# Local attention on one Trainium2 core: the neighbouring window's values, evicted by ACT in place of copied by POOL

## The chip, the cores and the metric

The kernel runs on 1 core of one Trainium2 chip. The metric is the device time of one execution in microseconds (us).

## The reference

The input is 8 sequences of 256 rows with 128 channels. First comes a block of linear attention (16 heads of 8 channels, exponential features) with a layer norm around it, then a block of two transformer layers. Each of these layers is a local attention and a gated feed-forward. The change is in the local attention:

```python
q, k, v = (to_heads(q), to_heads(k), to_heads(v))   # 8 heads of 64
q = l2norm(q) * qs
k = l2norm(k) * ksc
q, k = rotary_xpos(q, k)
# windows of 64 rows; each query sees its own window and the one before
bk, bv = (look_around(bk), look_around(bv))
sim = jnp.einsum('bhwid,bhwjd->bhwij', bq, bk)
sim = jnp.where(mask, -jnp.finfo(sim.dtype).max, sim)
attn = jax.nn.softmax(sim, axis=-1)
out = jnp.einsum('bhwij,bhwjd->bhwid', attn, bv)
```

## The kernel before

All rows stand as 16 items of 128 rows (`TILES`), two items per sequence (`UPS`), and everything stays on the core. An item holds two windows of 64 rows. Each engine has a program of its own, written out by hand, and waits on semaphores that count items; m = l * 16 + i is the count of item i in layer l.

The order of the work of a layer is that of `b_step(k)`, which each engine has with its own parts, for k from 0 to 19. In step k PE turns the input of item k, computes the scores of item k - 2, projects the queries of item k, sums the weighted values of item k - 3 (`b_weighted`, L1350), projects the output of item k - 4, projects the keys of item k and then the values of item k - 1 (`b_values`, L1287, into bank[0]), turns the rotated queries and keys of item k - 1 (`b_turned`, L1299), turns the first half of the softmax weights of item k - 2, turns the output of item k - 3 (`b_out_turn`, L1365, into bank[0] as well) and turns the second half of the weights.

ACT evicts PE's results from PSUM to SBUF in the same order: the shifted input hT, the turned weights, the turned output, the squares for the norms (L632, L636), the exponentials (L661), the values (`b_values`, L639), the turned keys b_kT and queries b_qT. DVE multiplies by the rotation tables, takes the maximum of the scores (b_mx, L982), adds the two rotation parts, scales them by the inverse norm into b_qk_rot (`b_normalised`, L968), normalises the output b_o and sums the squares (b_ss, L959). POOL computes the inverse norms from b_ss by a power and a minimum (`head_norms`, L463).

The matmul of the weighted values takes 128 keys on the partitions, in the order in which the items hold them. For the queries of an item's second window both windows of keys lie in the same item, so b_v serves as it is. For the first window, the upper 64 partitions must hold the last window of the item before. This is b_vb: POOL's `values_beside` (L471) makes it in SBUF, with two additions of zero (L477), one for each half of the partitions. The upper half comes from the other of b_v's two slots.

Three semaphores tie this together. ACT raises v_sb after it has evicted b_v. POOL waits for v_sb, and raises vb_sb by one after each half. PE's `b_weighted` waits for vb_sb (L1353), and so does ACT before it overwrites b_v with the next item (L643). Apart from that, bank[0] is shared: PE's `b_out_turn` for item i waits until the values of item i + 2 have left the bank (v_sb, L1368), since they were projected into it in the same step.

At the start, between two inverse norms of the linear attention, POOL fills b_v and b_vb with ones (L442), whose last column gives the softmax sums.

Of the kernel before, what the change touches and what calls it, by code (L numbers as in the profile page):

```python
# [17 lines left out]
P = 128  # L18
# [8 lines left out]
UPS = SEQ // P  # L27
# [61 lines left out]
def build(nc, x, Wqkv, bqkv, Wout, bout, omega, nodes, weights, wqkv, q_scale, k_scale, wo, ln_g, ln_b,  # L89
          w1, b1, w2, b2, c_rot_cos, c_rot_sin, c_masks, c_ident, c_causal, c_owner, c_node, out):  # L90
    with ExitStack() as ctx:
# [72 lines left out]
        b_kT = sb("b_kT", [P, HP, 2 * UPS, WIN])  # L164

        b_v = sb("b_v", [P, UPS, HEADS, VCOL])
        b_vb = sb("b_vb", [P, UPS, HEADS, VCOL])
        b_mx = sb("b_mx", [P, HEADS])
        b_p = sb("b_p", [P, HEADS, KEYS])
        b_pT = sb("b_pT", [P, HEADS, P])  # L170
# [93 lines left out]
        sqk_sb = sem("sqk_sb")  # L264
        v_ps = sem("v_ps")
        v_sb = sem("v_sb")
        vb_sb = sem("vb_sb")
        rot_ready = sem("rot_ready")
        qT_ps = sem("qT_ps")
        kT_ps = sem("kT_ps")  # L270
# [113 lines left out]
        @block.gpsimd  # L384
        def _(pool):
            G = nc.gpsimd
            for i, value in enumerate((-0.5, 0.5, EPS, 0.0)):
                G.memset(power[:, i:i + 1], value)
            pool.drain()

            def inverse_root(out, x):

                shape = list(out.shape)
                G.tensor_tensor(x, x, power[:, 2:3].broadcast_to(shape), ALU.add)
                pool.drain()  # L395
                return G.tensor_tensor(out, x, power[:, 0:1].broadcast_to(shape), ALU.pow)  # L396

            def copied(out, x, b):
                if isinstance(b, int):

                    return G.tensor_tensor(out, x, power[:, 3:4].unsqueeze(2).broadcast_to(list(out.shape)), ALU.add)
                return G.tensor_copy(out, x)

            def inverse_norm(out, x):

                G.tensor_tensor(out, x, power[:, 0:1].broadcast_to(list(out.shape)), ALU.pow)  # L406
                pool.drain()  # L407
                return G.tensor_scalar(out, out, 1e12, None, ALU.min)  # L408


            def a_rstds(i, g):
                pool.wait_ge(a_var[i], g + 1)
                at = i * (1 + g % 2)
                inverse_root(rstd[:, at], st2[:, at, :, 1]).then_inc(a_rstd[i], 1)

            def a_head_norms(b):
                pool.wait_ge(a_ss_ready, b + 1)
                inverse_norm(a_rn[:, b % 2], a_ss[:, b % 2]).then_inc(a_rn_ready, 1)

            def x_rstds(i, tiles):  # L420
                pool.wait_ge(x_var, i + 1)
                inverse_root(x_rstd[:, tiles], x_st2[:, tiles, 1]).then_inc(x_rstd_ready, 1)


            pool.wait_ge(root_in, 1)
            G.tensor_tensor(quad_t[:, 4], quad_t[:, 3], power[:, 1:2].broadcast_to([P, A_R]),
                            ALU.pow).then_inc(root_ready, 1)

            x_rstds(0, slice(0, UPS))
            G.memset(a_vz[:], 0.0).then_inc(a_zeroed, 1)  # L430
            pool.wait_ge(a_zeroed, 1)

            G.memset(a_vz[:, :, :, :, A_DIM:A_DIM + 1].rearrange("p b u h c -> p (b u h) c"), 1.0).then_inc(a_zeroed, 1)

            x_rstds(1, slice(UPS, TILES))
            a_head_norms(0)
            a_head_norms(1)
            for buf in (c_w1, c_w2, c_b1, hT, b_kT):
                G.memset(buf[:], 0.0).then_inc(zeroed, 1)

            for buf in (b_v, b_vb):
                G.memset(buf[:], 1.0).then_inc(zeroed, 1)  # L442

            pool.wait_ge(const_loaded, CONST_LOADS * 16)
            for l in range(DEPTH):
                for u in range(UPS):
                    at = l * UPS + u
                    G.tensor_tensor(t_cos[:, at], rot_cos[:, u], qk_scale[:, l], ALU.mult).then_inc(tables_ready, 1)
                    for half in range(2):
                        here = slice(half * DIM // 2, (half + 1) * DIM // 2)  # L450
                        there = slice((1 - half) * DIM // 2, (2 - half) * DIM // 2)
                        G.tensor_tensor(t_sin[:, at, :, here], rot_sin[:, u, :, here],
                                        qk_scale[:, l, :, there], ALU.mult).then_inc(tables_ready, 1)
            for g in range(BATCH + 2):
                if g >= 2:
                    a_rstds(0, g - 2)
                if g + 2 < BATCH:
                    a_head_norms(g + 2)
                if g >= 2:
                    a_rstds(1, g - 2)  # L460
            for l in range(DEPTH):

                def head_norms(i):  # L463
                    m = l * STEPS_B + i
                    pool.wait_ge(b_ss_ready, m + 1)
                    if m:
                        pool.wait_ge(rot_ready, m)
                    inverse_norm(b_rn[:], b_ss[:]).then_inc(b_rn_ready, 1)
                    pool.drain()  # L469

                def values_beside(i):  # L471

                    m, u = l * STEPS_B + i, i % UPS
                    pool.wait_ge(v_sb, m + 1)
                    for here, at in ((slice(0, WIN), u), (slice(WIN, P), 1 - u)):
                        zero = power[here, 3:4].unsqueeze(2).broadcast_to([WIN, HEADS, DIM])
                        G.tensor_tensor(b_vb[here, u, :, 0:DIM], b_v[here, at, :, 0:DIM], zero, ALU.add  # L477
                                        ).then_inc(vb_sb, 1)
                        pool.drain()  # L479

                def b_step(k):
                    if k < TILES:
                        head_norms(k)
                    if 0 <= k - 1 < TILES:
                        values_beside(k - 1)

                for k in range(TILES + 4):
                    b_step(k)


                def stream_out(b):

                    copied(c_x[:], xt(xc, b, 0, UPS), b).then_inc(cx_ready, 1)
                    pool.drain()  # L494
                    G.tensor_tensor(xt(xc, b, 0, UPS), c_x[:], c_b2[:].unsqueeze(1).broadcast_to([P, UPS, CH]),  # L495
                                    ALU.add).then_inc(xb_ready, 1)

                def rstds(m):
                    pool.wait_ge(c_var, m + 1)
                    inverse_root(c_rstd[:], c_st2[:, :, 1]).then_inc(c_rstd_ready, 1)  # L500

                def c_read(m):

                    pool.wait_ge(fT_ps, m)
                    pool.wait_ge(xb_ready, m)

                m1 = l * STEPS_C

                pool.wait_ge(ffn_w_loaded, (l + 1) * (FFN_LOADS * 16))
                pool.wait_ge(attn_added, l * STEPS_B + 3 * UPS)  # L510
                stream_out(0)
                c_read(m1 + 1)
                stream_out(1)
                rstds(m1)
                c_read(m1 + 2)
                stream_out(2)
                rstds(m1 + 1)
                rstds(m1 + 2)
                with pool.Fori(0, BATCH - 3) as b:
                    pool.wait_ge(attn_added, l * STEPS_B + b * UPS + 4 * UPS)  # L520
                    c_read(m1 + b + 3)
                    stream_out(b + 3)
                    rstds(m1 + b + 3)


            for f in range(PARTS + 1):
                if f < PARTS:
                    here = slice(f * TILES // PARTS, (f + 1) * TILES // PARTS)
                    pool.wait_ge(f_var, f + 1)
                    inverse_root(f_rstd[:, here], f_st2[:, here, 1]).then_inc(f_rstd_ready, 1)  # L530
                if f >= 1:
                    here = slice((f - 1) * TILES // PARTS, f * TILES // PARTS)
                    pool.wait_ge(f_normed, f)
                    G.tensor_tensor(f_y[:, here, :], f_y[:, here, :], x1[:, here, :], ALU.add).then_inc(f_ready, 1)  # L534
# [3 lines left out]
        def _(act):  # L538
# [79 lines left out]
            for l in range(DEPTH):  # L618
# [20 lines left out]
                def b_values(i):  # L639
                    m = l * STEPS_B + i  # L640
                    act.wait_ge(v_ps, m + 1)
                    if m:
                        act.wait_ge(vb_sb, 2 * m)  # L643
                    each = bank[0][:].rearrange("p (h d) -> p h d", h=HEADS)
                    copy(b_v[:, i % UPS, :, 0:DIM], each).then_inc(v_sb, 1)

                def b_queries(i):
                    act.wait_ge(qT_ps, l * STEPS_B + i + 1)
# [446 lines left out]
        def _(pe):  # L1095
# [162 lines left out]
            for l in range(DEPTH):  # L1258
# [91 lines left out]
                def b_weighted(i, r):  # L1350
                    m, u = l * STEPS_B + i, i % UPS
                    if r == 0:
                        pe.wait_ge(vb_sb, 2 * m + 2)  # L1353
                    pe.wait_ge(pT_sb, 2 * m + r + 1)
                    for k in range(HP):
                        h = 2 * k + r
                        at = h // 4 * 512 + h % 4 * VCOL
                        for w in range(2):
                            last = T.matmul(wide[0][w * WIN:(w + 1) * WIN, at:at + VCOL],  # L1359
                                            b_pT[:, r * HP + k, w * WIN:(w + 1) * WIN],  # L1360
                                            (b_vb, b_v)[w][:, u, h, :], start=True, stop=True)
                    if r:
                        last.then_inc(o_ps, 1)

# [139 lines left out]
```

## Time and profile before

| | us |
|---|---|
| median of 3 runs | 615.8 |
| lowest and highest of them | 615.31, 615.96 |
| the profiled execution's own time | 610.76 |
| its span | 609.0 |
| PE busy | 517.0 (85%) |
| DVE busy | 467.9 (77%) |
| POOL busy | 383.2 (63%) |
| ACT busy | 340.8 (56%) |

The span runs from the first to the last instruction of the profiled execution; the own time adds what lies around it. PE is TensorE's matmuls, PEld its weight loads, DVE VectorE, ACT ScalarE, POOL GpSimd. The shares are averages over stages: the linear attention lasts until about 187 us, local attention of the first layer until about 345, its feed-forward until about 391, then come the second layer's two stages and the last norm. The mean granted clock of TensorE was 0.953 of full speed.

### The profile page before, as it was taken

Reading aid. Unit: us, or ns where it says so; the run is one execution under the profiler, and the core shown is the slowest. Engines: PE = TensorE matmul, PEld = TensorE weight load, DVE = VectorE, ACT = ScalarE, POOL = GpSimd, SP = SyncE. Lnnn points to the kernel's source line nnn. Section 1 sums busy time; section 2 is a strip of 40 time slices with the busy share of each in tenths; the row PEclk is TensorE's granted clock in tenths of the full one; section 3 lists DMA queues with packets and bytes.
Section 4 is the critical chain, followed back from the end, with each engine's and each line's share of the span. In section 5 each row is a group of like instructions: output and inputs, shape, how many; then the busy total and the mean of one; then the engine's idle time right before and its main releaser. Section 6 shows DMA issues by size and latency. Waiting matters only on the chain.

```text
span 609.0 us, 14037 instructions
## 1 busy us (share of the span) xinstructions
PE 517.0 (85%) x5376; PEld 365.0 (60%) x5376; DVE 467.9 (77%) x898; ACT 340.8 (56%) x786; POOL 383.2 (63%) x286
## 2 busy tenths in 40 slices
PE   1379999999975899999998689769999999878980
PEld 0246666656552466767776578536677777656870
DVE  4745688877767899999997246389999999934646
ACT  1225545554521677878786354357777878654520
POOL 3999667778113668877887233068678788833306
PEclk9859999999995999999999999989999999998995
DMA  7101000000000000000000200100000000000002
GB/s 191 36 7 34 1 3 2 1 2 1 2 2 0 2 2 1 2 3 2 2 2 2 70 0 1 24 16 3 1 2 2 3 1 2 1 2 2 0 0 69
DMA packets 12024, 7.57 MB, mean 12 GB/s; under 512 B 3986, under 2 KB 11580, under 8 KB 11964
## 3 DMA queue, kind: packets, MB, share of 16 engines
q1 hardware_dynamic: 11964, 6.74, 4.0%
q8 instruction: 41, 0.67, 0.5%
q14 instruction: 19, 0.16, 0.1%
HBM read 5.69 MB, written 1.05 MB: 11 GB/s over the span
## 4 chain that ended last, share of the span: by engine, by line
POOLq 50%; issue 36%; POOL 11%; DVE 2%; PE 1%; ACT 0%; DVEq 0%; ACTq 0%
POOLq L407 27%; POOLq L479 18%; POOL xc L495 2%; POOL rstd L396 2%; POOLq L395 2%; POOL a_rn L406 2%; POOLq L469 2%; POOLq L494 1%; DVE b_qk_rot L744 1%; POOL a_rn L408 1%; DVE b_ra L966 1%; POOL f_rstd L396 1%; POOL c_rstd L396 1%; POOL f_y L534 1%; POOL x_rstd L396 1%
## 5 line engine op out<-in xcount | busy, mean ns | idle before, releaser
L406 POOL TENSOR_TENSOR b_rn<-b_ss,power 128x16 f32<-128x16 f32 x32 | 93.5, 2922 | 60.8 <-DVE b_ss L959 60.8
L477 POOL TENSOR_TENSOR b_vb<-b_v,power 64x512 f32<-64x512 f32 x64 | 115.0, 1796 | 11.8 <-issue 10.3
L406 POOL TENSOR_TENSOR a_rn<-a_ss,power 128x64 f32<-128x64 f32 x8 | 84.4, 10546 | 21.2 <-DVE a_ss L797 21.2
L1270 PE MATMUL wide<-b_wqkv,hT 128*128 128x512 f32 x128 | 72.5, 659 | 10.0 <-DVE b_ra L744 8.5
L661 ACT ACTIVATE b_p<-wide,b_mx 128x128 f32<-128x128 f32 x256 | 69.3, 389 | 5.5 <-DVE b_mx L982 5.5
L744 DVE TENSOR_TENSOR b_qk_rot<-b_ra,b_rn 128x1024 f32<-128x1024 f32 x32 | 60.6, 1895 | 0.5 <-POOL b_rn L408 0.4
L1434 PE MATMUL wide<-c_hT,c_w 128*128 128x256 f32 x192 | 50.9, 403 | 5.5 <-ACT c_hT L716 5.0
L565 ACT ACTIVATE a_exp<-wide,feat_bias 128x1024 f32<-128x1024 f32 x32 | 35.6, 1114 | 31.1 <-PE wide L1127 30.6
L1148 PE MATMUL wide<-a_f 64*128 64x128 f32 x768 | 52.6, 285 | 0.0
L1148 PEld LDWEIGHTS wide<-a_f 64*128 64x128 f32 x768 | 46.7, 192 | 6.7 <-issue 5.5
L744 DVE TENSOR_TENSOR a_S<-wide,causal 128x1024 f32<-128x1024 f32 x32 | 39.1, 1222 | 10.8 <-PE wide L1148 10.7
L1296 PEld LDWEIGHTS wide<-ident,b_qk_rot 128*128 128x128 f32 x256 | 29.4, 141 | 29.1 <-DVE b_qk_rot L744 24.7
L1359 PEld LDWEIGHTS wide<-b_vb,b_pT 128*64 128x64 f32 x512 | 32.4, 137 | 21.2 <-issue 20.4
L982 DVE TENSOR_REDUCE b_mx<-wide 128x8 f32<-128x1024 f32 x32 | 38.7, 1210 | 7.3 <-PE wide L1329 7.2
L1434 PEld LDWEIGHTS wide<-c_hT,c_w 128*128 128x128 f32 x192 | 35.8, 200 | 14.0 <-ACT c_gelu L710 4.8
L959 DVE TENSOR_REDUCE b_ss<-b_sq 128x16 f32<-128x1024 f32 x32 | 38.6, 1207 | 5.4 <-ACT b_sq L636 5.4
L540 ACT ACTIVATE a_S<-wide 128x512 f32<-128x512 f32 x32 | 19.1, 597 | 40.6 <-PE wide L1148 40.6
L1296 PE MATMUL wide<-ident,b_qk_rot 128*128 128x128 f32 x256 | 33.5, 274 | 9.4 <-DVE b_qk_rot L744 9.4
L966 DVE TENSOR_TENSOR b_ra<-b_ra,b_rb 128x1024 f32<-128x1024 f32 x32 | 40.8, 1276 | 0.2
L744 DVE TENSOR_TENSOR b_rb<-wide,t_sin 128x512 f32<-128x512 f32 x64 | 40.7, 675 | 0.0
L744 DVE TENSOR_TENSOR b_ra<-wide,t_cos 128x512 f32<-128x512 f32 x64 | 40.7, 675 | 0.0
L1127 PE MATMUL wide<-a_qkT,omega_pad 64*128 64x512 f32 x128 | 37.5, 664 | 2.0 <-ACT a_exp L565 1.3
(144 smaller groups left out, 1170.1 us busy)
## 6 DMA issues: line engine op xcount, KB each, us to landing
b_wqkv<-L_ffn_wqkv SPq DMA_DIRECT2D x2, 768.0 KB, 4.8
result<-f_y SPq DMA_DIRECT2D x4, 256.0 KB, 2.3
c_w<-L_ffn_w SPq DMA_DIRECT2D x4, 170.5 KB
x<-L_attn_x SPq DMA_DIRECT2D x1, 512.0 KB, 5.3
b_wo<-L_ffn_wo SPq DMA_DIRECT2D x2, 256.0 KB, 5.5
x<-L_attn_x SPq DMA_DIRECT2D x1, 384.0 KB, 3.6
masks_f<-c_masks SPq DMA_DIRECT2D x1, 256.0 KB, 2.8
c_w<-L_ffn_w SPq DMA_DIRECT2D x2, 128.0 KB
```

The costliest lines, as they stand in the source:

```text
L406: G.tensor_tensor(out, x, power[:, 0:1].broadcast_to(list(out.shape)), ALU.pow)
L407: pool.drain()
L477: G.tensor_tensor(b_vb[here, u, :, 0:DIM], b_v[here, at, :, 0:DIM], zero, ALU.add).then_inc(vb_sb, 1)
L479: pool.drain()
L661: last = nc.scalar.activation(b_p[:, h], wide[2][:, h * KEYS:(h + 1) * KEYS], ACT.Exp, bias=b_mx[:, h:h + 1], scale=-1.0)
L744: return V.tensor_tensor(out, a, b, ALU.mult)
L966: V.tensor_tensor(b_ra[:], b_ra[:], b_rb[:], ALU.add).then_inc(rot_sum, 1)
L982: V.tensor_reduce(out=b_mx[:], in_=wide[2][:].rearrange("p (h j) -> p h j", j=KEYS), axis=AXX, op=ALU.min).then_inc(mx_ready, 1)
L1148: return T.matmul(where, f[rows, r, 1, keys * P:(keys + 1) * P], f[rows, r, 0, queries * P:(queries + 1) * P], start=True, stop=True)
L1270: return T.matmul(out, hT[:, i // UPS % 2, at:at + P], b_wqkv[:, a * INNER:(a + 1) * INNER], start=True, stop=True)
L1296: last = T.transpose(out[:, c * P:(c + 1) * P], b_qk_rot[:, at:at + P], ident[:])
L1434: last = T.matmul(wide[g][:, c * SEQ:(c + 1) * SEQ], c_w1[:, g, c * P:(c + 1) * P], c_hT[:], start=True, stop=True)
```

## The change

b_vb gets four slots in place of two. ACT evicts the values three times from bank[0]: into b_v as before, the lower 64 partitions into slot i % 4 of b_vb, and the upper 64 into slot (i + 1) % 4, that of the next item. v_sb is raised after the third copy. POOL's `values_beside` is gone, with the semaphore vb_sb and the waits on it; PE's `b_weighted` waits for v_sb instead.

```diff
-        b_vb = sb("b_vb", [P, UPS, HEADS, VCOL])
+        b_vb = sb("b_vb", [P, 4, HEADS, VCOL])
...
-        vb_sb = sem("vb_sb")
...
-                def values_beside(i):
-
-                    m, u = l * STEPS_B + i, i % UPS
-                    pool.wait_ge(v_sb, m + 1)
-                    for here, at in ((slice(0, WIN), u), (slice(WIN, P), 1 - u)):
-                        zero = power[here, 3:4].unsqueeze(2).broadcast_to([WIN, HEADS, DIM])
-                        G.tensor_tensor(b_vb[here, u, :, 0:DIM], b_v[here, at, :, 0:DIM], zero, ALU.add
-                                        ).then_inc(vb_sb, 1)
-                        pool.drain()
-
                 def b_step(k):
                     if k < TILES:
                         head_norms(k)
-                    if 0 <= k - 1 < TILES:
-                        values_beside(k - 1)
-
-                for k in range(TILES + 4):
+
+                for k in range(TILES):
                     b_step(k)
...
                 def b_values(i):
                     m = l * STEPS_B + i
                     act.wait_ge(v_ps, m + 1)
-                    if m:
-                        act.wait_ge(vb_sb, 2 * m)
                     each = bank[0][:].rearrange("p (h d) -> p h d", h=HEADS)
-                    copy(b_v[:, i % UPS, :, 0:DIM], each).then_inc(v_sb, 1)
+                    copy(b_v[:, i % UPS, :, 0:DIM], each)
+                    copy(b_vb[0:WIN, i % 4, :, 0:DIM], each[0:WIN])
+                    copy(b_vb[WIN:P, (i + 1) % 4, :, 0:DIM], each[WIN:P]).then_inc(v_sb, 1)
...
                 def b_weighted(i, r):
                     m, u = l * STEPS_B + i, i % UPS
                     if r == 0:
-                        pe.wait_ge(vb_sb, 2 * m + 2)
+                        pe.wait_ge(v_sb, m + 1)
                     pe.wait_ge(pT_sb, 2 * m + r + 1)
...
-                                            (b_vb, b_v)[w][:, u, h, :], start=True, stop=True)
+                                            b_v[:, u, h, :] if w else b_vb[:, i % 4, h, :], start=True, stop=True)
```

## Rows read from the trace of the kernel before

**Rows 1.** The page, chain that ended last, share of the span by engine.
```profile
POOLq 50%; issue 36%; POOL 11%; DVE 2%; PE 1%; ACT 0%; DVEq 0%; ACTq 0%
```

**Rows 2.** Windows: busy us (and instructions) of PE, PEld, DVE, ACT, POOL; granted clock; DMA.
```profile
230.00:315.00 85.00, 85.00 (x1022) 61.45 (x1025) 85.00 (x111) 67.79 (x180) 68.86 (x41) 1.00 0.01 2
```

**Rows 3.** Timeline of one step, DVE: start us, busy us, engine, line, operation.
```profile
266.62 1.94 DVE L744 TENSOR_TENSOR b_qk_rot<-b_ra,b_rn 128x1024 f32<-128x1024 f32 x1
...
272.79 1.21 DVE L982 TENSOR_REDUCE b_mx<-wide 128x8 f32<-128x1024 f32 x1
```

**Rows 4.** Timeline of the same step, PE, up to the next step's values.
```profile
267.18 1.02 PE L1270 MATMUL wide<-b_wqkv,hT 128*128 128x512 f32 x2
268.04 1.02 PE L1270 MATMUL bank<-b_wqkv,hT 128*128 128x512 f32 x2
268.90 1.04 PE L1296 MATMUL wide<-ident,b_qk_rot 128*128 128x128 f32 x8
269.77 0.60 PE L1347 MATMUL wide<-ident,b_p 128*128 128x128 f32 x4
270.29 0.63 PE L1370 MATMUL bank<-ident,b_o 128*128 128x128 f32 x4
...
271.63 1.04 PE L1329 MATMUL wide<-b_kT,b_qT 64*64 64x128 f32 x32
...
276.60 1.02 PE L1270 MATMUL bank<-b_wqkv,hT 128*128 128x512 f32 x2
```

**Rows 5.** Timeline of the same step, ACT; in brackets the idle time before and its releaser.
```profile
268.24 0.60 ACT L636 ACTIVATE b_sq<-wide 128x512 f32<-128x512 f32 x1 [0.37 <-PE wide L1270]
...
269.55 0.60 ACT L540 ACTIVATE b_v<-bank 128x512 f32<-128x512 f32 x1 [0.71 <-POOL b_vb L477]
...
270.04 0.59 ACT L540 ACTIVATE b_kT<-wide 128x512 f32<-128x512 f32 x1
```

**Rows 6.** Groups by form, ACT: count, busy us, mean ns, idle before and releaser.
```profile
L540 ACT ACTIVATE b_v<-bank 128x512 f32<-128x512 f32 x32 | 19.2, 601 | 24.8 <-POOL b_vb L477 23.1 <-PE bank L1270 1.7
...
L544 ACT ACTIVATE hT<-wide 64x256 f32<-64x256 f32 x32 | 12.1, 379 | 33.9 <-PE wide L1415 33.5
...
L540 ACT ACTIVATE a_oT<-bank 128x256 f32<-128x256 f32 x8 | 3.0, 381 | 6.3 <-PE bank L1196 6.3
```

**Rows 7.** Timeline: the layer's first b_qk_rot, and POOL's additions beside and without DVE.
```profile
198.25 1.23 DVE L744 TENSOR_TENSOR b_qk_rot<-b_ra,b_rn 128x1024 f32<-128x1024 f32 x1 [0.21 <-POOL b_rn L408]
...
265.50 1.97 POOL L477 TENSOR_TENSOR b_vb<-b_v,power 64x512 f32<-64x512 f32 x1 [0.16 <-issue]
...
267.63 1.83 POOL L477 TENSOR_TENSOR b_vb<-b_v,power 64x512 f32<-64x512 f32 x1 [0.16 <-issue]
...
330.13 1.03 POOL L477 TENSOR_TENSOR b_vb<-b_v,power 64x512 f32<-64x512 f32 x1 [0.77 <-ACT b_v L540]
```

**Rows 8.** Timeline: first steps of both layers, and step 16 of the first.
```profile
211.21 0.41 PE L1315 MATMUL wide<-masks,ident_bf 64*64 64x512 bf16 x4 [0.49 <-ACT b_qT L540]
...
216.59 0.64 ACT L540 ACTIVATE b_v<-bank 128x512 f32<-128x512 f32 x1
...
218.82 0.60 PE L1370 MATMUL bank<-ident,b_o 128*128 128x128 f32 x4
...
328.52 1.09 PE L1296 MATMUL wide<-ident,b_qk_rot 128*128 128x128 f32 x8 [1.57 <-DVE b_qk_rot L744]
...
420.49 0.63 PE L1370 MATMUL bank<-ident,b_o 128*128 128x128 f32 x4 [0.15 <-ACT b_v L540]
```

**Rows 9.** Timeline of the prologue: POOL's fill of b_vb, and DVE behind an inverse norm.
```profile
44.99 0.96 POOL L442 MEMSET b_vb<- 128x1040 f32 x1
...
61.36 0.76 DVE L744 TENSOR_TENSOR a_qkn<-a_qk,a_rn 128x256 f32<-128x256 f32 x2 [0.97 <-POOL a_rn L408]
```

**Rows 10.** Line L1270, PE: duration ns min/median/max, first and last start us.
```profile
L1270 PE MATMUL wide<-b_wqkv,hT x128: 592/595/1222, 187.9 to 521.4; 128*128 128x512 f32 x128
```

## The prediction

> **What bounds the kernel now.** I read the chain that ended last first. It puts much of the time on POOL's queue [rows 1], because the inverse norms on POOL link one step of local attention to the next. Its releasers are inferred, so I asked for busy times over ten steps in the middle of a layer: PE is busy 85.00 us of 85.00, DVE 85.00 of 85.00, ACT 67.79 and POOL 68.86 [rows 2]. Two engines are full, and POOL isn't one of them. The timeline of one step says with what. The values' matmuls start at 268.04 and again at 276.60 [rows 4]: a step is 8.56 us. DVE's operations stand end to end; the longest is b_qk_rot, 1.94 us [rows 3]. PE runs its groups end to end too, with one small hole. The transposes of b_o into bank[0] (L1370) start at 270.29, 0.14 us after ACT has ended the eviction of b_v from the same bank (269.55 + 0.60 = 270.15) [rows 4, 5]. That is the wait on v_sb in `b_out_turn` (L1368), and it already ends last: the 12 matmuls ahead of it start 0.109 apart (eight between 268.90 and 269.77), so PE would have been there at 268.90 + 1.31 = 270.21. The hole costs 0.08 us a step, and PE's own work is 8.48 of each 8.56.
>
> **What goes.** Two POOL additions per step, 64 in all, of 1.97 and 1.83 us [rows 7], lie beside other work, so their own time is no gain. They do two things. They hold b_v's eviction: its matmuls end at 268.04 + 1.02 = 269.06, and ACT follows a matmul by 0.04 (L636 starts at 268.24, the keys end at 267.18 + 1.02 = 268.20), so b_v could start at 269.10. It starts at 269.55, right after POOL's second addition (267.63 + 1.83 = 269.46) [rows 4, 5, 7]: 0.45 us comes back. And they stretch DVE: the layer's first b_qk_rot, with no addition beside it, took 1.23 us, the one beside two additions 1.94; an addition alone took 1.03 [rows 3, 7]. So 0.71 us comes off DVE's step: 8.56 - 0.71 = 7.85. A rule bears on this: the Trainium skill, "SBUF — State Buffer", section "Who interferes with whom", says that a DVE instruction with two SBUF inputs and a GpSimd one that reads SBUF block each other for a whole instruction. By that rule, the trace agrees: 0.71 us vanishes from each such b_qk_rot.
>
> **What comes.** Two more ACT copies per step, of 64 partitions by 512 elements. No row has that form. The length of a row decides, not the partitions: 64x256 took 379 ns, 128x256 took 381, and b_v's 128x512 took 601 [rows 6]. I take 0.60 each, and the spacing of b_v and b_kT, 0.49 (269.55, 270.04) [rows 5]: 0.98 for the two. The bounds are 0.38 each (0.27 apart), if half the partitions were worth half the row, and 0.64, as b_v at 216.59 took [rows 8]. Nothing makes them free.
>
> **The path.** v_sb rises only after the third copy, and `b_out_turn` for item i waits for the values of item i + 2, which are evicted in the same step. With the change: matmuls end at 269.06, copies start at 269.10, 269.59 and 270.08, the last ends at 270.68, and PE follows 0.14 later at 270.82 instead of 270.29: **+0.53 us**. From there to the next values PE has 276.60 - 270.29 = 6.31 us of its own work [rows 4], which nothing in the change shortens. The circle becomes 2.78 + 6.31 = 9.09 us against 8.56. Is something else late? ACT has 0.1 x 67.79 + 0.98 = about 7.8 us of work, DVE 7.85, both under 9.09. b_kT and b_qT stand behind the copies and move by the same 0.53 as PE. b_mx starts 0.12 after the scores' end (271.63 + 1.04 = 272.67, 272.79) [rows 3, 4], so DVE, exactly full today, will wait there about 1.2 us a step: that is where the relief of b_qk_rot goes. Moving the wait of L1353 from vb_sb to v_sb costs nothing: the values were evicted two steps before. Queued behind PE's longer wait are the second weights' transposes, the next input and the scores; all of it is in the 0.53.
>
> **Ends of a layer.** The wait stands in steps 3 to 15 (before step 3 nothing is turned out; step 16 has no new projections). In the first layer PE already waits for b_qT at 211.21 [rows 8]. The copies make that some 0.6 later (0.98 less POOL's hold of that step), the shorter b_qk_rot takes most back, and the turn of 218.82 comes at 216.59 + 0.6 + 0.98 + 0.60 + 0.14 = 218.9, +0.1. In the second layer the early evictions wait for nothing of POOL's and the exponentials stand ahead of them; the same working gives about +0.85 at 420.49. Then 12 intervals of 0.53 are 6.4. In step 16 PE waits 1.57 for b_qk_rot (328.52) [rows 8]; this is DVE's path and gives back its 0.71 and about 0.45 more, as DVE comes to it unqueued: -1.2. Per layer: 0.1 + 6.4 - 1.2 = 5.3 and 0.85 + 6.4 - 1.2 = 6.1.
>
> **Prologue.** b_vb doubles, and so does its fill, 0.96 to 1.87: +0.91 on POOL, ahead of an inverse norm for which DVE waits 0.97 at 61.36 [rows 9]. POOL's queue is unbroken between them, so I count +0.9; the other end is 0, if attention has slack there. At a layer's end POOL, without its additions, reaches the feed-forward's first copies sooner, but PE turns them only after its own tail: nothing.
>
> **Sum.** 5.3 + 6.1 + 0.9 = 12.3 us. The profiled execution had a span of 609.0 and a time of 610.76, so 623.1 by its own measure. The median of the runs shown is 615.8, 5.0 (0.8%) above it; I carry the difference over unscaled: **628.1 us**.
>
> **Rivals.**
> *DVE decides.* If PE's fullness is only how the ends of its matmuls are modelled, DVE's 7.85 sets the step: 27 steps by 0.71 are 19.2, with some 2.4 at the ends and 0.9 against: 595. The skill's lock rule taken alone gives this answer. For it: DVE has no gap. Against: PE's groups leave 0.08 in 8.56. Chance 0.04.
> *The evictions don't hold PE.* PE's 8.48 sets the step: -0.08 x 26 = -2.1, -2.4 at the two ends, +0.9: 612.2. Against it is the 0.14 between b_v and the turn. It decides if the last copy ends by 270.07, so if two copies add under 0.4 together. Chance 0.05.
> *Cheap half-height copies.* At 0.27 apart the last ends at 269.86 + 0.38 = 270.24, +0.09 a step: 26 x 0.09 = 2.3; the ends of a layer then give back about 1.5 each, the prologue takes 0.9: 615.9, no change. Chance 0.05.
> *PE's clock.* PE had the granted clock 1.00 in rows 2, and L1270 took 592 to 1222 ns between the two levels, 2.4 and 1.2 GHz [rows 10]. If the new holes bring one more step to the lower one, its PE work of some 7.5 us doubles: 635.6. Chance 0.04.
> *My case*: 0.82.
>
> **Numbers.** A difference of 0.2% (1.2 us) is about what a measurement of this kernel can tell from none. Faster: the first two rivals and a little of the third, 0.10. Same: the rest of the third, 0.04. Slower: mine and the clock, 0.86. My own case runs from 622 (copies midway between 0.38 and 0.60) over 627.2 (prologue 0) to 631.2 (all three copies at 0.64: 0.12 more in 26 steps). 620.5 to 632 holds it with both together; the four rivals, 0.18, lie outside.
>
> **What would show it.** Right: a step of 9.09 us; three copies 0.49 apart, 0.60 each; PE's idle before L1370 released by b_v, about 0.6 a step; b_qk_rot at 1.23; DVE waiting 1.2 a step for L1329 before b_mx; a_qkn's wait of 0.97 grown to 1.9. Wrong: a step under 8.56, copies of 64 partitions well under 0.6, or a granted clock under 1.00 in the middle of a layer.

## The result and the profile after

The changed kernel takes 631.27 us (median of 4 runs, 630.94 to 631.27), the one before 615.69: a ratio of 1.026, with an interval of 1.023 to 1.029. It is 15.6 us slower, where 12.3 were forecast.

The profiled execution of the changed kernel took 630.94 us, with a span of 629.1. That is 20.1 above the 609.0 of before, more than the medians differ. A second profile of the kernel before (run 10), in an execution of 615.19 us, had a span of 613.4, 15.7 below that of the changed kernel; runs 7 to 10 show where the two profiles of before differ.

The window of [rows 2] again, with the same columns:

```profile
230.00:315.00 85.00, 80.06 (x942) 57.26 (x940) 74.12 (x103) 73.66 (x183) 28.58 (x18) 1.00 0.01 2
```

PE and DVE were both full. Now neither is: PE has 4.94 us of holes in 85, DVE 10.88, and nothing else has filled up; ACT has 11.3 to spare. The granted clock is still 1.00. A kernel in which no engine is full is held by a chain that goes from engine to engine. PE's timeline of one step shows where, and answers to [rows 4] (L1357 is L1370 of before, L1257 is L1270):

```profile
266.91 1.02 PE L1257 MATMUL bank<-b_wqkv,hT 128*128 128x512 f32 x2
...
269.79 0.63 PE L1357 MATMUL bank<-ident,b_o 128*128 128x128 f32 x4 [0.55 <-ACT b_vb L527]
...
276.10 1.02 PE L1257 MATMUL bank<-b_wqkv,hT 128*128 128x512 f32 x2
```

A step is 276.10 - 266.91 = 9.19 us, 0.63 above the 8.56 of before. The one hole stands before the transposes into bank[0], and an eviction of b_vb ends it. ACT's timeline of the same step, which answers to [rows 5]:

```profile
267.97 0.60 ACT L527 ACTIVATE b_v<-bank 128x512 f32<-128x512 f32 x1 [0.26 <-PE bank L1257]
268.46 1.18 ACT L527 ACTIVATE b_vb<-bank 64x512 f32<-64x512 f32 x2
269.67 0.60 ACT L527 ACTIVATE b_kT<-wide 128x512 f32<-128x512 f32 x1
```

b_v now starts 0.04 after its matmuls (266.91 + 1.02 = 267.93), as forecast. The two half copies together are busy 1.18, twice 0.59, from 268.46 to 269.65: the second starts only when the first has ended. PE follows 0.14 later. The waits of the whole span (total us, times, longest) say the same. The first row is what PE lost. The other two are where DVE's relief went; in the kernel before they were 7.2 us and 5.4 us in 4 waits each:

```profile
PE bank L1357 <- ACT b_vb L527: 14.2, 26, 0.6
...
DVE b_mx L969 <- PE wide L1316: 30.2, 32, 3.0
...
DVE b_ss L946 <- ACT b_sq L623: 15.9, 29, 3.0
```

In the step shown DVE waits 0.84 us before b_mx and 0.33 before b_ss. b_qk_rot, 1.94 us in [rows 3], is down to 1.23 in this step and to 1.25 on average over the 32 of them, and the step is no shorter for it.

### The profile page after: what moved, and what is told of

Same layout as the page of the kernel before. It is cut to its first block, busy times and chain, and to the rows that moved or that the text cites. A ratio compares the mean times of both kernels' runs of the same rounds, so it can differ in the third digit from the quotient of the medians.

```text
span 629.1 us, 13942 instructions
## 1 busy us (share of the span) xinstructions
PE 521.2 (83%) x5376; PEld 367.4 (58%) x5376; DVE 454.5 (72%) x898; ACT 377.2 (60%) x850; POOL 271.6 (43%) x222
## 4 chain that ended last, share of the span: by engine, by line
PE 36%; issue 25%; POOLq 17%; ACT 10%; POOL 9%; DVE 2%; DVEq 0%; ACTq 0%
POOLq L406 14%; PE wide L1257 9%; ACT b_vb L527 4%; PE wide L1316 4%; PE bank L1367 4%; PE wide L1346 4%; PE bank L1257 3%; PE wide L1421 3%; ACT b_v L527 3%; PE bank L1357 2%; POOL rstd L395 2%; PE bank L1334 2%; PE wide L1450 2%; PE wide L1302 2%; POOLq L394 1%
## 5 line engine op out<-in xcount | busy, mean ns | idle before, releaser
L1257 PE MATMUL wide<-b_wqkv,hT 128*128 128x512 f32 x128 | 72.9, 662 | 9.5 <-DVE b_ra L731 8.2
L801 DVE TENSOR_SCALAR a_f<-a_exp,feat_ends 128x1024 f32<-128x1024 f32 x32 | 30.5, 952 | 15.3 <-ACT a_exp L552 15.0
L731 DVE TENSOR_TENSOR b_qk_rot<-b_ra,b_rn 128x1024 f32<-128x1024 f32 x32 | 40.0, 1250 | 0.5 <-POOL b_rn L407 0.4
L953 DVE TENSOR_TENSOR b_ra<-b_ra,b_rb 128x1024 f32<-128x1024 f32 x32 | 38.9, 1216 | 0.2
```

The lines of the kernel that those rows point to most:

```text
L731: return V.tensor_tensor(out, a, b, ALU.mult)
L1257: return T.matmul(out, hT[:, i // UPS % 2, at:at + P], b_wqkv[:, a * INNER:(a + 1) * INNER], start=True, stop=True)
```

## The experiments

"The step" is always the time from one item's values matmuls, or b_v eviction, to the next one's in the middle of a layer. A layer's length is taken from the start of its first squares for the norms to the start of its last b_mx.

**1. No second set of values at all.** POOL's additions are dropped from the kernel before, with their waits.

```diff
-                    if 0 <= k - 1 < TILES:
-                        values_beside(k - 1)
...
-                    if m:
-                        act.wait_ge(vb_sb, 2 * m)
...
-                        pe.wait_ge(vb_sb, 2 * m + 2)
+                        pe.wait_ge(v_sb, m + 1)
```

> The kernel before without POOL's additions and without the waits on them, nothing in their place; b_vb keeps its ones, so the neighbour windows' values are left out. Theory (PE's own work is the floor): the step goes from 8.56 to 8.48 us, PE stays full, DVE gets a hole of some 0.6 us a step with b_qk_rot at 1.23, and with the ends of the layers the kernel gains 3 to 6 us. Rival (DVE decides): the step is 7.85 us and the kernel gains about 20 us.

Measured: 604.5 us, ratio 0.985 (0.981 to 0.990). A window of 80 us in the middle of a layer, and two evictions of b_oT, one step apart, from ACT's timeline:

```profile
230.00:310.00 80.00, 80.00 (x952) 58.80 (x953) 75.80 (x106) 65.86 (x173) 28.58 (x18) 1.00 0.01 2
```

```profile
261.53 0.59 ACT L538 ACTIVATE b_oT<-bank 128x512 f32<-128x512 f32 x1
...
269.98 0.59 ACT L538 ACTIVATE b_oT<-bank 128x512 f32<-128x512 f32 x1
```

The step is 8.45 (from b_v to b_v as well, 266.61 and 275.06): PE stays full, DVE gets a hole of 4.2 us in 80, and b_qk_rot's 0.71 us don't come through. PE's own work is the floor, and the rival by which DVE decides is gone. The gain, 11.3 us by the medians, was twice what I expected. The two profiled executions differ by 7.9 us of span (609.0 and 601.1), and neither has the collision of run 7 (DVE's a_f near 41 us, an operation of the linear attention, can run into POOL's fills). The two layers are 4.2 and 4.1 us shorter (142.6 to 138.4, 142.0 to 137.9). Their steps give 24 times 0.11, or 2.6 us; the rest lies in the first and the last steps of each layer, which PE doesn't fill. The other 3.4 us of the median are about the size of that collision. That fewer runs of this kernel met it isn't shown; its four runs spread from 602.9 to 609.2.

**2. One extra eviction in place of two.**

```diff
-                    copy(b_vb[0:WIN, i % 4, :, 0:DIM], each[0:WIN])
-                    copy(b_vb[WIN:P, (i + 1) % 4, :, 0:DIM], each[WIN:P]).then_inc(v_sb, 1)
+                    copy(b_vb[0:WIN, i % 4, :, 0:DIM], each[0:WIN]).then_inc(v_sb, 1)
```

> The changed kernel without its third eviction; v_sb rises after the second copy, and the upper half of b_vb keeps its ones. Theory (the last eviction of bank[0] holds PE's next transposes): values' matmuls 1.02, lag 0.04, copy 0.49, copy 0.58 to 0.60, lag 0.14, then 6.31 of PE make a step of 8.6 us, 0.59 less than the 9.19 of the changed kernel; 28 steps give about 16 us less, so the kernel comes back to the time of before within 2 us. Rival (ACT's total work decides): ACT's work falls only from some 7.9 to 7.3 us of each step and had 1.3 us of idle time already, so the step would hardly move.

Measured: 613.6 us, ratio 0.997 (0.994 to 1.000), 2.2 under the kernel before; the step is 8.59 (b_v at 264.59 and at 273.18). One copy less moves the step by 0.60, though ACT was idle for over an eighth of it in the changed kernel. ACT's total work isn't the cause. The two copies don't cost the same: from none (run 1) to one the step grows by 0.14, from one to two by 0.60. With a single extra copy most of it still lies under PE's own work ahead of the transposes into bank[0]. ACT's timeline holds a surprise:

```profile
264.59 0.60 ACT L527 ACTIVATE b_v<-bank 128x512 f32<-128x512 f32 x1 [0.26 <-PE bank L1256]
265.09 0.58 ACT L527 ACTIVATE b_vb<-bank 64x512 f32<-64x512 f32 x1
265.56 0.59 ACT L527 ACTIVATE b_kT<-wide 128x512 f32<-128x512 f32 x1
```

b_kT starts 0.47 after a half copy of 0.58. It is overlapped with a copy of 64 partitions, which the theory of the next run doesn't allow.

**3. Both extra copies over 128 partitions.**

```diff
-                    copy(b_vb[0:WIN, i % 4, :, 0:DIM], each[0:WIN])
-                    copy(b_vb[WIN:P, (i + 1) % 4, :, 0:DIM], each[WIN:P]).then_inc(v_sb, 1)
+                    copy(b_vb[:, i % 4, :, 0:DIM], each)
+                    copy(b_vb[:, (i + 1) % 4, :, 0:DIM], each).then_inc(v_sb, 1)
```

> The changed kernel with both extra copies made over all 128 partitions; the neighbour windows' values are overwritten with the wrong half. Theory (an ACT instruction of 64 partitions isn't overlapped by the one behind it, one of 128 is): the copies start 0.49 apart in place of 0.49 and 0.59, b_kT starts 0.49 after the third in place of 0.62, the step is 9.09 us in place of 9.19, and the kernel is about 3 us faster than the changed one. Rival (the overlap is lost because the third copy reads the bank or writes the tensor of the second): the step stays 9.19.

Measured: 629.2 us, ratio 1.023 (1.019 to 1.027), 2.1 us under the changed kernel, where 3 were expected. The evictions:

```profile
268.89 1.08 ACT L527 ACTIVATE b_vb<-bank 128x512 f32<-128x512 f32 x2
269.85 0.62 ACT L527 ACTIVATE b_kT<-wide 128x512 f32<-128x512 f32 x1
```

Two copies of twice the height are busy 1.08 us in place of 1.18, b_kT starts 0.96 after the first of them, and the step is 9.09, the one predicted. So the whole height costs less than two halves. The rival falls: here too the third copy reads the bank and writes the tensor of the second, and it is overlapped. This run agrees with the theory it was made for, but run 2 doesn't; run 4 decides.

**4. The upper half before the lower.** The last two evictions exchange their places, and nothing else.

```diff
-                    copy(b_vb[0:WIN, i % 4, :, 0:DIM], each[0:WIN])
-                    copy(b_vb[WIN:P, (i + 1) % 4, :, 0:DIM], each[WIN:P]).then_inc(v_sb, 1)
+                    copy(b_vb[WIN:P, (i + 1) % 4, :, 0:DIM], each[WIN:P])
+                    copy(b_vb[0:WIN, i % 4, :, 0:DIM], each[0:WIN]).then_inc(v_sb, 1)
```

> The changed kernel with the last two evictions exchanged: b_v, then the upper half, then the lower. All of the work is done. The run with one copy showed a lower half overlapped by the 128-partition copy behind it (0.47 from start to start), against the theory that 64 partitions lose the overlap. New theory (the overlap is lost where the first partition changes between neighbours, 0 to 64 or 64 to 0): b_v to upper is now 0.60 to 0.62 apart in place of 0.49, upper to lower 0.59, and lower to b_kT 0.47 to 0.49 in place of 0.62; v_sb rises 0.1 later, so the step is 9.28 to 9.32 and the kernel 2 to 3 us slower than the changed one. Rival (64 partitions lose it with the one behind, whatever comes): 0.49 and 0.59 as before, step 9.19, no difference.

Measured: 636.2 us, ratio 1.035 (1.031 to 1.040), 4.9 us slower than the changed kernel, where 2 to 3 were expected. The step is the expected 9.32 (the next b_v starts at 278.39), which makes 3.1 us of them in 24 steps. By the profiles another 1.2 us lie in the first and last steps of the layers.

```profile
269.07 0.60 ACT L527 ACTIVATE b_v<-bank 128x512 f32<-128x512 f32 x1 [0.26 <-PE bank L1257]
269.68 1.19 ACT L527 ACTIVATE b_vb<-bank 64x512 f32<-64x512 f32 x2
270.78 0.58 ACT L527 ACTIVATE b_kT<-wide 128x512 f32<-128x512 f32 x1
```

From b_v to an upper half it is 0.61 (0.49 to a lower half before), and b_kT starts 0.09 before the lower half ends at 270.87. The theory of the 64 partitions falls: the overlap of some 0.1 us is lost where neighbours begin at different partitions, 0 and 64, in either direction. One rival is left. In no run do two upper halves follow each other, so it may be that an upper half is never overlapped with a neighbour, whatever that is.

**5. The half copies off the path.** b_vb is filled from b_v in SBUF, one step later, and v_sb rises after the first eviction again.

```diff
-                    copy(b_v[:, i % UPS, :, 0:DIM], each)
-                    copy(b_vb[0:WIN, i % 4, :, 0:DIM], each[0:WIN])
-                    copy(b_vb[WIN:P, (i + 1) % 4, :, 0:DIM], each[WIN:P]).then_inc(v_sb, 1)
+                    copy(b_v[:, i % UPS, :, 0:DIM], each).then_inc(v_sb, 1)
+
+                def values_beside(i, half):
+                    if half == 0:
+                        act.wait_ge(v_sb, l * STEPS_B + i + 1)
+                    here = slice(half * WIN, (half + 1) * WIN)
+                    copy(b_vb[here, (i + half) % 4, :, 0:DIM], b_v[here, i % UPS, :, 0:DIM]).then_inc(vb_sb, 1)
...
+                    if 0 <= k - 2 < TILES:
+                        values_beside(k - 2, 0)
                     if k < TILES:
                         b_squares_q(k)
                     if 0 <= k - 2 < TILES:
                         b_exp(k - 2, 0)
                         b_exp(k - 2, 1)
+                        values_beside(k - 2, 1)
```

> The changed kernel with v_sb raised after the first eviction; the two half copies into b_vb read b_v in SBUF and stand one step later in ACT's order, where ACT was idle (ahead of each half of the squares). All of the work is done. Theory (it was the wait on bank[0], not ACT's load, that cost 0.63 us a step): ACT has the same two copies as in the changed kernel, and yet the step falls from 9.19 to PE's floor of 8.45 to 8.5 us, b_qk_rot stays at 1.23, and the kernel takes 603 to 606 us, 10 to 13 under the one before. Rival (ACT's load decides): the step stays above 8.9 and the kernel above 620.

Measured: 613.4 us, ratio 0.995 (0.993 to 0.997).

```profile
240.00:300.00 60.00, 60.00 (x731) 44.28 (x730) 56.33 (x79) 57.57 (x143) 22.39 (x15) 1.00 0.01 2
```

```profile
263.40 0.63 ACT L528 ACTIVATE b_vb<-b_v 64x512 f32<-64x512 f32 x1
...
264.60 0.60 ACT L528 ACTIVATE b_v<-bank 128x512 f32<-128x512 f32 x1
```

ACT is busier than in the changed kernel (57.57 of 60, against 73.66 of 85), and PE is full: the step is 8.45 (the next b_v starts at 273.05). That settles the cause. The same two copies cost nothing in the middle of a layer once bank[0] doesn't wait for them. The kernel's time came out 7 us above the range that I expected, in two places. This run has the collision of runs 7 and 10 (an a_f of 5.46 us); without it, in run 11, the kernel takes 5.5 us less. And the layers are 140.2 and 140.8 us long, where run 1 has 138.4 and 137.9. That is lost at their beginning: counted from the first squares, PE's first transposes of b_o come 1.3 us later than in run 1 in the first layer and 2.4 us later in the second. At the end of a layer nearly nothing is lost: the last b_mx follows the one before it by 7.65 us here and 7.66 in run 1.

**6. PE turns b_o later.**

```diff
-                    if 0 <= k - 3 < TILES:
-                        b_out_turn(k - 3)
                     if 0 <= k - 2 < TILES:
                         b_weights_turned(k - 2, 1)
+                    if 0 <= k - 3 < TILES:
+                        b_out_turn(k - 3)
```

> The changed kernel with PE's transposes of b_o moved behind those of the second half of the weights, so that 0.44 us of PE work lies under the evictions. All of the work is done. Theory (the evictions hold PE through bank[0], and right behind stands b_qT, which ACT evicts after them): the wait before L1357 shrinks from 0.55 to about 0.1, PE then waits for b_qT at the scores instead, and the step falls only by about 0.1, to 9.05 to 9.15. Rival (bank[0] is the only thing that is late): the step falls by the full 0.44 to 8.75, 12 us in all.

Measured: a step of 9.11; 625.8 us, ratio 1.018 (1.014 to 1.023). Its profiled execution met no collision (run 7): of the 5.1 us between its span and that of the changed kernel, 3.0 lie ahead of the local attention.

```profile
266.92 0.41 PE L1302 MATMUL wide<-masks,ident_bf 64*64 64x512 bf16 x4 [0.28 <-ACT b_qT L527]
```

0.44 us of work lie under the evictions now, and 0.08 come out. The next thing late is b_qT, which ACT evicts behind the same copies (L1302 begins the scores). To hide the wait on the bank isn't enough; the copies must leave this place in ACT's order.

**7. The doubled fill alone.**

```diff
-        b_vb = sb("b_vb", [P, UPS, HEADS, VCOL])
+        b_vb = sb("b_vb", [P, 4, HEADS, VCOL])
```

> The kernel before with b_vb of four slots, of which it uses two: only the fill at the start doubles. Theory (POOL's run of fills holds the shared port, and DVE's a_f that meets it waits till the run ends): the run is 0.9 us longer, the profile shows one a_f of over 5 us near 41, and the kernel is 0.9 us slower in its timed runs. Rival (the stage absorbs it): no difference.

Measured: 615.4 us, ratio 1.000 (0.998 to 1.002). The expected 0.9 us doesn't show in the time; an interval of that width could hide it. The profile shows the mechanism, an a_f of 5.47 us. It also shows that in this execution the delay didn't last: the local attention starts 1.1 us later than in run 10 (194.43, 193.30), but its first layer is 1.0 us shorter (142.6, 143.6), and the spans are 613.6 and 613.4. The first profile of before has a layer of 142.6 too, so it isn't shown that the layer absorbed the delay, as the rival has it. DVE's a_f of the changed kernel, and that of the unchanged kernel in run 10, with POOL's row just ahead of it:

```profile
41.39 5.66 DVE L801 TENSOR_SCALAR a_f<-a_exp,feat_ends 128x1024 f32<-128x1024 f32 x1 [2.48 <-ACT a_exp L552]
```

```profile
41.26 4.60 DVE L814 TENSOR_SCALAR a_f<-a_exp,feat_ends 128x1024 f32<-128x1024 f32 x1 [2.48 <-ACT a_exp L565]
...
40.70 0.37 POOL L408 TENSOR_SCALAR a_rn<-a_rn 128x64 f32<-128x64 f32 x1 [0.16 <-issue]
41.02 1.10 POOL L439 MEMSET c_w<- 128x768 f32 x2
```

In the first profile of the kernel before, DVE was there first:

```profile
40.84 0.81 DVE L814 TENSOR_SCALAR a_f<-a_exp,feat_ends 128x1024 f32<-128x1024 f32 x1 [2.48 <-ACT a_exp L565]
```

```profile
40.87 0.87 POOL L408 TENSOR_SCALAR a_rn<-a_rn 128x64 f32<-128x64 f32 x1 [0.16 <-issue]
```

a_f at 40.84 took 0.81 and POOL's minimum, 0.03 later, waited (0.87 in place of 0.37). Where POOL's minimum is through and its fills have begun, a_f waits for the whole run of them. It is a race of a few tenths of a microsecond, and the profile of before had won it.

**8, 9. The fills at the very start.** All of POOL's fills of weights, hT, b_kT, b_v and b_vb go before its first wait, in the kernel before and in the changed one.

```diff
+            for buf in (c_w1, c_w2, c_b1, hT, b_kT):
+                G.memset(buf[:], 0.0).then_inc(zeroed, 1)
+
+            for buf in (b_v, b_vb):
+                G.memset(buf[:], 1.0).then_inc(zeroed, 1)
             pool.wait_ge(root_in, 1)
...
-            for buf in (c_w1, c_w2, c_b1, hT, b_kT):
-                G.memset(buf[:], 0.0).then_inc(zeroed, 1)
-
-            for buf in (b_v, b_vb):
-                G.memset(buf[:], 1.0).then_inc(zeroed, 1)
```

> The kernel before with all of POOL's fills (weights, hT, b_kT, b_v, b_vb) moved to the very start, where POOL waits for the first loads. Theory (in most runs of the kernel before, but not in its profiled one, the fills meet DVE's a_f near 41 us and hold it for some 5 us): no a_f over 1.2 us, the timed median falls by 4 to 5 us to 611, and its runs come closer together than the 611.1 to 616.7 seen so far. Rival (the 5 us between the profiled time and the median are something else, such as loads): less than 1.2 us of change.

> The changed kernel with the same move of the fills. Theory: its profiled run, which did meet the collision, shows a_f at 0.81 again, and the kernel takes 626 to 627 us in place of 631.3; the distance to the kernel before with moved fills is then the local attention alone, 15 to 16 us. Rival: no change.

Measured: 612.4 us (611.3 to 613.7) for the kernel before, ratio 0.995 (0.993 to 0.997), and 626.8 (626.3 to 627.3) for the changed one, ratio 1.018 (1.015 to 1.022). Neither has a long a_f: the one near 41 us takes 0.81 in both. The first gains 3.4 us, less than the 4 to 5 expected, the second 4.5. The distance between them is 14.4 us, where 15 to 16 were expected. By the profiles it lies in the local attention: its layers are 6.3 and 8.1 us longer in the changed kernel.

**10. The kernel before, once more.**

> The kernel before, unchanged, one more profile. Theory: in an execution of about 615.8 us it shows one a_f of 4 to 5 us near 41, beside POOL's fills, and everything behind is as late as in the changed kernel's profile less 0 to 1 us; in an execution of about 611 it shows none.

It took 615.19 us, and a_f 4.60, as its row above shows. Its layers need 143.6 and 142.0 us; the changed kernel's need 149.9 and 150.0. The first profile of before had 142.6 and 142.0. So of the 4.4 us between the two spans of the same kernel, 3.3 arise ahead of the local attention, where a_f is 3.8 us longer, and 1.1 in the first steps of the first layer, for a reason that no run shows.

**11, 12. The best of both.** Run 5 with early fills, and the same with both half copies behind the exponentials where a layer begins and ends.

```diff
-                    if 0 <= k - 2 < TILES:
+                    if 3 <= k < TILES:
                         values_beside(k - 2, 0)
...
                         b_exp(k - 2, 1)
+                        if not 3 <= k < TILES:
+                            values_beside(k - 2, 0)
                         values_beside(k - 2, 1)
```

> Both changes that helped: the half copies read b_v in SBUF in ACT's idle places, and POOL's fills stand at the very start. All of the work is done. Theory: the two are independent, so the 4 us of the fills come off the 613.4 of the first and the kernel takes 609 us, 6 to 7 under the one before; the step stays 8.45. Rival: a gain that overlaps, 611 or more.

> As the run with SBUF copies and early fills, but in each layer's first steps and last ones both half copies stand behind the exponentials, since there nothing is idle ahead of them. All of the work is done. Theory: in the last steps the copy ahead of the exponentials is on the path (step 16 took 7.78 us with it and 6.71 without any copies), so each layer gains 0.5 to 1 us, 608 in all. Rival: the end of a layer is bound by PE and DVE alone, no difference to its sister run.

Measured: 607.9 us, ratio 0.988 (0.986 to 0.991), and 608.2, ratio 0.990 (0.987 to 0.992). The first is 7.5 us faster than the kernel before, 1 us better than expected. The second is no faster than the first, where 0.5 to 1 us a layer was expected. Its profile shows no gain at the end of a layer (7.68 us between the last two b_mx, against 7.65). It does show one at the beginning of the second layer, which is 139.0 us long in place of 140.8, but none in the first (140.2 and 140.1), and the medians don't show it either. Better places for the copies weren't tried.

## Why the prediction was right, and where it was off

**The mechanism** was the one forecast: b_v evicted 0.45 us sooner after its matmuls, v_sb later all the same, PE's transposes into bank[0] held, PE's 6.3 us behind them unchanged, and DVE's relief turned into waiting. Runs 2 and 5 show it from both sides. The rival by which DVE decides fell with run 1. The one by which the evictions don't hold PE fell with the 0.55 us before L1357. The half-height copies weren't cheap (0.58 to 0.61 us), and the granted clock was 1.00 in the middle of both layers. (The sum of that rival, with its own terms, gives 616.0 and not 615.9.) DVE waits the 1.2 us a step that were forecast, but in two places, 0.84 before b_mx and 0.33 before b_ss.

**The step** was mis-sized: 9.09 us forecast, 9.19 measured. The first term at fault is "the spacing of b_v and b_kT, 0.49 ... 0.98 for the two". The spacing of two 128-partition copies was used for a lower half followed by an upper one, where it is 0.59. Run 3, with copies like those of the row, has the 9.09. The sum counts 12 intervals in each layer, and 24 times 0.10 is 2.4 of the 3.3 us missed.

**The ends of the layers** were mis-sized too, and the errors partly cancel. The span by stages, against run 10, which met the same collision:

| us | before (run 10) | changed | more | forecast |
|---|---|---|---|---|
| up to the first layer's squares | 193.3 | 194.3 | 1.0 | 0.9 |
| first layer, to its last b_mx | 143.6 | 149.9 | 6.3 | 5.3 |
| from there to the second layer's squares | 60.4 | 60.3 | -0.1 | 0 |
| second layer, to its last b_mx | 142.0 | 150.0 | 8.0 | 6.1 |
| the rest | 74.0 | 74.5 | 0.5 | 0 |
| span | 613.4 | 629.1 | 15.7 | 12.3 |

Counted from a layer's first squares, the first transposes of b_o into bank[0] come 0.3 us later in the first layer and 2.0 in the second, where 0.1 and 0.85 were forecast. The kernel before then needs two more steps (9.09 and 8.87 us) to come to its 8.56, while the changed one has 9.19 at once. That takes 0.8 off the 12 intervals, and it was not in the sum. From step 15's transposes to the last b_mx the kernel before needs 10.92 us and the changed one 10.15, in both layers: step 16 gave back 0.8 us, where 1.2 was forecast. Together with the step's error this makes the 6.3 and 8.0. Against the profile on which the prediction was built, whose first layer took 142.6, the first layer is 7.4 longer. What the last 0.5 us are isn't settled.

**The prologue** has the size that was forecast, by luck. The forecast had DVE's wait of 0.97 us for an inverse norm grow to 1.9; the changed kernel has 0.39 of that wait. The longer fill is paid in a_f, which waits for all fills (4.60 us in run 10, 5.66 in the changed kernel). That price arises only where POOL wins the race, and in the profile on which the prediction was built it had not. In run 7 the longer fill alone didn't lengthen the kernel by an amount that shows. The race also makes up most of the 5.0 us by which that profile lay under the median: moving the fills took 3.4 us off the median. I carried the 5.0 over unscaled, without asking what they were. That held because the changed kernel's profiled execution, with which its other runs agree within 0.4 us, met the collision, and so did that of run 10, which lies near the median of before.

## What to carry to other kernels

When a queue of evictions frees a PSUM bank for the next matmul, look at how much work of its own PE has left ahead of that wait. A copy between the last matmul and that semaphore was nearly free here while it fitted under that work (0.14 us for the first), and was paid in full behind it (0.60 for the second), however idle ACT was on average. Releasing the bank after one copy and duplicating from SBUF later took the whole cost out of the step. To take contention off a full engine brings only what the next full engine leaves, here at most 0.11 us of 0.71. And when the profiled execution is 0.8% under the median, look for a race between two engines before resting a sum on it.

## What the runs showed of the hardware

Two ACT copies of 128 partitions by 512 overlap by 0.1 us (0.60 each, 0.49 apart). The overlap was lost wherever the next one began at another partition: lower half to upper 0.59, upper to lower 0.60, upper to all 128 0.62, all to upper 0.61; it was kept from all to lower (0.49) and from lower to all (0.47). Two upper halves in a row weren't measured, so these figures would also fit an upper half that is never overlapped.

DVE's a_f, a tensor_scalar from SBUF to SBUF, took 4.60 to 5.66 us in place of 0.81 where it started just after POOL's fills had begun. The length follows that of the fills (5.46 to 5.66 with b_vb's fill doubled), and with the fills moved away it was 0.81 again. The Trainium skill, "SBUF — State Buffer", section "Who interferes with whom", has it that a tensor_scalar can enter modes in which it takes the port pair that DVE shares with GpSimd, and that whoever issues first then holds the pair for the whole instruction while the other blocks. By that rule, the trace agrees that whoever comes first wins; but the loser here waited for a whole run of seven fills standing back to back, not for one of them. Which mode a_f ran in, no row shows.
